# Four graph layers on one core: every engine loop written out as straight code

### What is the reference?

```python
def _L0_gnn_ref(x, adj, mask, weight, w_ih, w_hh, b_ih, b_hh):   # 5 steps of a gated convolution
    A = (adj != 0).astype(x.dtype); h = x
    for l in range(weight.shape[0]):
        m = jnp.einsum('bnd,de->bne', h, weight[l])
        agg = jnp.einsum('bij,bid->bjd', A, m)
        h = _gru_cell(agg, h, w_ih, w_hh, b_ih, b_hh)
    return h * mask[..., None]
# _L1_gnn_ref: two normalised graph convolutions (128 -> 256 -> 128, relu) on each of 5 groups of nodes,
#              weighted and added up
# _L2_gnn_ref: graph attention: leaky scores, masked softmax over 128 nodes, attention @ Wh, norm, exact GELU
def _L3_gnn_ref(h_e, adj, ...):                                   # one node after the other
    def step(h, i):
        x = jnp.take(h_e, i, axis=1); row = jnp.take(norm_adjT, i, axis=1)
        x_par = jnp.einsum('bj,bjd->bd', row, h)
        r, z = sigmoid of (x @ W_ioux.T + b_ioux + x_par @ W_iouh.T + b_iouh), split in two
        hc = jnp.tanh(x @ W_coux.T + b_coux + x_par * r @ W_couh.T + b_couh)
        h_new = z * x_par + (1.0 - z) * hc
        h = jax.lax.dynamic_update_slice(h, h_new[:, None, :], (0, i, 0))
        return (h, None)
    h_out, _ = jax.lax.scan(step, h_e, jnp.arange(n))
    return h_out
x = _layernorm(x + _L0_gnn_ref(...)); x = _layernorm(x + _L1_gnn_ref(...))
x = _layernorm(x + _L2_gnn_ref(...)); x = _layernorm(x + _L3_gnn_ref(...))
```

### What does the change do?

Each loop of an engine becomes a Python loop, so that the builder writes its body out once per turn, with constants in place of the register. The order of the instructions, their shapes and their semaphores stay. The same edit is made in all 21 places; three of them:

```diff
@@ layer 0, all five engines
         def pairs(eng, body):
 
             body(0)
-            with eng.Fori(1, PAIRS - 1) as it:
+            for it in range(1, PAIRS - 1):
                 body(it)
             body(PAIRS - 1)
@@ finishing stage, ScalarE
-            with act.Fori(0, ROUNDS) as it:
+            for it in range(0, ROUNDS):
                 for s in range(2):
                     part = hn[:, bass.ds((it * 2 + s) * CHUNK, CHUNK), :]
                     nc.scalar.activation(part, part, ACT.Gelu).then_inc(gelu_ready, 1)
@@ scan, VectorE (ScalarE, GpSimd and TensorE alike)
             dve.sem_inc(added, 1)
-            with dve.Fori(0, P // SPAN) as span:
+            for span in range(0, P // SPAN):
                 dve.wait_ge(inverse_in, span * 16 + 16)
...
```

More of the change, by code:

```diff
@@ L619, in _ @@
             sp.dma_start(dram["inverse_n"], node_degree[:]).then_inc(inverse_stored, 16)
-            with sp.Fori(0, ROUNDS) as it:
+            for it in range(0, ROUNDS):
                 for s in range(SLOTS):
@@ L663, in _ @@
             nc.gpsimd.memset(ones_q[:], 1.0).then_inc(ones_set, 1)
-            with pool.Fori(0, ROUNDS) as it:
+            for it in range(0, ROUNDS):
                 for s in range(SLOTS):
@@ L700, in _ @@
             nc.vector.tensor_tensor(b2w[:], b2[:], weight[:], ALU.mult).then_inc(fuse_ready, 1)
-            with dve.Fori(0, ROUNDS) as it:
+            for it in range(0, ROUNDS):
                 for s in range(SLOTS):
@@ L761, in _ @@
             pe.wait_ge(w_in, 32)
-            with pe.Fori(0, ROUNDS) as it:
+            for it in range(0, ROUNDS):
                 for s in range(SLOTS):
@@ L1144, in _ @@
             normalise(0)
-            with act.Fori(1, ROUNDS) as it:
+            for it in range(1, ROUNDS):
                 normalise(it)
@@ L1402, in lay_rows @@
                                    ps[:, TURN, half * 2 * P:(half + 1) * 2 * P]).then_inc(h_nm_ready, 1)
-            with act.Fori(0, P // SPAN) as span:
+            for span in range(0, P // SPAN):
                 nc.scalar.copy(adj_span[:], adj[:, :, bass.ds(span * SPAN, SPAN)]).then_inc(span_copied, 1)
@@ L1444, in _ @@
             builds = {p * S + s + half: (pair, half) for (p, s), pair in when.items() for half in range(2)}
-            with pool.Fori(0, P // SPAN) as span:
+            for span in range(0, P // SPAN):
                 for n in range(SPAN):
@@ L1646, in _ @@
             spreads_behind = {1: {3: (1,), 4: (2,)}, 2: {3: (1, 2), 4: (3, 4), 5: (6, 7)}}
-            with pe.Fori(0, P // SPAN) as span:
+            for span in range(0, P // SPAN):
                 for chunk in range(8):
```

### What did one profiled run look like?

One profiled execution on the slowest core, in us unless ns is written; L12 is line 12 of the kernel. 1 busy time (PEld: TensorE's weight loads), 2 busy tenths in 40 slices (PEclk: granted clock), 3 DMA queues, 4 the chain that ended last, 5 costly groups with the idle time before them and its releaser, 6 DMA issues. The chain is left out here.

```text
span 1415.3 us, 25334 instructions
## 1 busy us (share of the span) xinstructions
PE 1128.2 (80%) x7716; PEld 791.6 (56%) x7716; DVE 924.8 (65%) x2891; ACT 531.3 (38%) x1234; POOL 542.8 (38%) x785
## 2 busy tenths in 40 slices
PE   8999999999999995899928663055966875886793
PEld 5565656566665653899926552044644654564561
DVE  3676868677676764126266777625777776776776
ACT  3444444444444441131304443762332332332331
POOL 2343333343343431002033666623543552552653
PEclk9999999999999995565658776556566566565555
DMA  4020201011010001100010000273433353344221
GB/s 133 1 65 1 64 0 64 18 46 50 15 64 0 20 1 58 32 0 0 0 71 30 30 0 0 49 283 125 105 95 117 87 113 118 87 84 147 53 62 45
DMA packets 53060, 82.56 MB, mean 58 GB/s; under 512 B 14903, under 2 KB 27591, under 8 KB 52455
## 3 DMA queue, kind: packets, MB, share of 16 engines
q1 hardware_dynamic: 50374, 80.43, 20.1%
q10 hardware_dynamic: 2592, 0.97, 0.3%
HBM read 58.24 MB, written 8.81 MB: 47 GB/s over the span
## 5 line engine op out<-in xcount | busy, mean ns | idle before, releaser
L294 POOL TENSOR_TENSOR zh<-z,h 128x512 f32<-128x512 f32 x64 | 95.2, 1488 | 245.0 <-ACT z L237 245.0
L1619 PE MATMUL ps<-x_near,wh 128*32 128x64 f32 x2048 | 78.0, 296 | 57.4 <-DVE x_near L1504 54.7
L375 DVE SCALAR_TENSOR_TENSOR n_pre<-ps,b_hh,r 128x512 f32<-128x512 f32 x80 | 59.6, 745 | 83.9 <-ACT r L235 83.3
L1415 ACT ACTIVATE ps<-ps,bias 128x64 f32<-128x64 f32 x128 | 37.1, 290 | 178.1 <-PE ps L1619 178.1
L235 ACT ACTIVATE r<-ps,b_rz 128x512 f32<-128x512 f32 x80 | 55.0, 687 | 118.4 <-PE ps L504 118.4
L385 DVE TENSOR_TENSOR n<-n,z 128x512 f32<-128x512 f32 x80 | 70.4, 880 | 43.9 <-ACT n L247 43.1
L1619 PEld LDWEIGHTS ps<-x_near,wh 128*32 128x32 f32 x2048 | 49.3, 149 | 87.6 <-DVE x_near L1504 80.2
L1454 POOL TENSOR_TENSOR x_near<-x_near,coefs 128x64 f32<-128x64 f32 x124 | 40.3, 325 | 143.5 <-DVE x_near L1536 73.1
L1470 POOL TENSOR_TENSOR sums<-sums,far 128x256 f32<-128x256 f32 (+7 forms) x116 | 88.0, 759 | 17.2 <-DVE sums L1562 17.2
L237 ACT ACTIVATE z<-ps,b_rz 128x512 f32<-128x512 f32 x80 | 55.0, 688 | 82.2 <-PE ps L508 82.2
L504 PE MATMUL ps<-agg_sb,w_both 128*128 128x512 f32 x160 | 83.0, 600 | 0.0
(11 more groups left out here) (216 smaller groups left out, 2773.8 us busy)
## 6 DMA issues: line engine op xcount, KB each, us to landing
coefs<-near_coefs SPq DMA_DIRECT2D x16, 320.0 KB, 7.1
coefs<-near_coefs SPq DMA_DIRECT2D x16, 288.0 KB, 7.3
h_in<-in_x_fm SPq DMA_DIRECT2D x16, 256.0 KB
x_rows<-in_x_nm SPq DMA_DIRECT2D x16, 256.0 KB
adj<-in_adj_nm SPq DMA_DIRECT2D x16, 256.0 KB, 8.9
X<-in_x_nm SPq DMA_DIRECT2D x8, 512.0 KB, 4.3
x_in<-X SPq DMA_DIRECT2D x16, 256.0 KB, 2.4
staged<-X SPq DMA_DIRECT2D x8, 512.0 KB, 3.4
```

Of the source, the lines that this page charges most:

```text
L294: nc.gpsimd.tensor_tensor(zh[:, s, :], z[:, s, :], src[:, s, :], ALU.mult).then_inc(zh_ready, 1)
L375: nc.vector.scalar_tensor_tensor(out=n_pre[:, s, :], in0=ps[:, HN[s], :], scalar=b_hh[:, 2:3], in1=r[:, s, :], op0=ALU.add, op1=ALU.mult). ...
L1619: one = nc.tensor.matmul(ps[rows, bank, column], wh[:, which, rows], moving, start=False, stop=True, skip_group_check=True)
```

### What were the times without the change?

| what | value |
|---|---|
| measured time, median of 3 runs | 1416.15 us (1415.11 to 1417.57) |
| profiled execution's own time, its span | 1417.21 us, 1415.3 us |
| busy of the span | PE 1128.2 (80%), DVE 924.8 (65%), POOL 542.8 (38%), ACT 531.3 (38%) |
| instructions counted | 25334 |
| instruction fetches by DMA | 49 packets of 0.80 MB, 45 packets of 0.36 MB |
| DMA share of 16 engines | 20.1% on the main queue |
| layer 0; layers 1 and 2 with the finish; scan | to about 560; 560 to 946; 946 to 1415 us |

### Did it help?

New time over old: 0.9848, so faster.

The kernel after takes 1394.92 us (median of 4 runs, 1393.21 to 1395.44), against 1415.89 us before (median of 4 runs, 1415.11 to 1417.57). The ratio is 0.9848, 95% interval 0.9831 to 0.9865. The profiled execution of the kernel after has a span of 1393.4 us, that of the kernel before 1415.3 us: 21.9 us less. A ratio with an interval is the one on record for the runs and can differ a little from the quotient of the two medians beside it.

The account below looks back on a forecast made before the run. It took TensorE to bound layer 0, VectorE's idle to show at the scan's turns and ScalarE to pace the finishing stage: 1416.2 - 11 - 3.8 - 1 = about 1400 us, range 1386 to 1411 us.

Parts of the forecast that it names:

- a fetch of the loop body anew: Scan turns: VectorE's idle, 13.7 us over three turns, read as fetching its loop body anew, which straight code fetches ahead.
- 11 us were forecast: Three scan turns: 13.7 us of VectorE idle, less about 1.3 us in two of them, gives about 11 us gain.
- the subtraction of 1.3 us in two turns: Scan turns: about 1.3 us taken off the idle in two turns, as TensorE was not yet done.
- 3.2 of 4.41 us lay on the path: Scan turn: TensorE finished the copied group at 1073.75, so 3.2 us of VectorE's idle delay transposes and first node.
- The table loads of the finishing stage: Finishing stage: four GELU rounds each begin with a 1.28 us load; written out, one should do, saving 3.8 us.
- ScalarE is the pacemaker: Finishing stage: ScalarE sets the pace, so three table loads saved were counted as 3.8 us of time.
- TensorE's pause of 8.5 us at the same turns: Scan turns: TensorE idles 8.5 us but gets little back, as its next matmuls wait for block rows by DMA.
- Constants in place of register arithmetic: Scan nodes: constants ahead of each wait may save about 1 us in all over 128 serial nodes.
- The 10 ns per node: Scan: assumed saving on each of 128 serial nodes from constants ahead of each wait, about 1 us in all.
- Layers 0 to 2: Nothing expected in layer 0, bound by TensorE, nor much in layers 1 and 2, where VectorE runs without a gap.
- The feared stalls of straight code in TensorE: Layer 0: 3 us stalls on seven pairs, one for each of four spans, add 33 us, about 1433; slower 0.08.

### Why was the prediction right in its time and wrong in two of its terms?

The main cause of the gain is one idle of VectorE. In the kernel before, VectorE sat idle 4.41, 4.83 and 4.51 us after each of the three backward branches of its loop over the spans of the scan, 13.7 us in all, while the first node of the next span waited for its copy. With this one loop written out and the other twenty kept, the kernel took 1396.5 us against 1413.7 us, ratio 0.9875 (0.9833 to 0.9916). The whole change has 0.9848 (0.9831 to 0.9865). With the other three loops of the scan written out and VectorE's kept the ratio was 1.0004.

- **The place and the kind of the gain: right.** The prediction put most of it at the turns of the scan, in VectorE, and called it a fetch of the loop body anew. Instructions were fetched inside the idle, and with VectorE's loop written out alone one of the instruction queues carried 35 packets instead of 45. The idle vanished with the branch alone. With two spans in each turn it was there once, 3.8 us, at the one branch left. Added loops of memsets on VectorE turned in 0.41 to 0.46 us with bodies of 120 and 240, and in 2.9 to 3.7 us with bodies of 360 and more. The scan's body has 653 instructions in the built program, 159 of them for semaphores; the longest of VectorE's other loops has 206, and the kernel before shows no idle without a releaser above 0.3 us in any of them. The Trainium skill, page "Runtime: NRT & Kernel Launch", section "Instruction fetch mechanics", says that a taken branch whose target is outside the two pages held at the time forces a fetch before execution goes on; by that rule short bodies turn free and long ones stall, and the traces agree. It gives 256 instructions to a page, so that a body of 360 would lie within two, while the body of 360 stalled and the memsets paused every 128; there the measurement decides. What sets the length of one stall, 2.9 to 3.7 us behind the memsets and 3.8 to 4.9 us in the scan, where other transfers filled the DMA engines, stays open.
- **Its size: 11 us were forecast, 17.0 came.** The step that failed is the subtraction of 1.3 us in two turns, and the claim that 3.2 of 4.41 us lay on the path because TensorE finished the copied group at 1073.75. The copy reads the second group, which was complete in the run of 64 matmuls that ended at 1072.2, before VectorE was through with its norm at 1072.5; in the other two turns that run was over 2.3 and 0.6 us before VectorE was free. So the whole 13.7 us lay on the path. Another 2.9 us came behind it, between the copy and the first node, which the sum had at nothing: in the first turn TensorE worked this stretch at a granted clock of 1.00, where behind an idle of 3.9 us it had 0.65, and the stretch was 1.0 us shorter; in the other two it had 1.00 in place of 0.50 and 0.51.
- **The table loads of the finishing stage: 3.8 us were forecast, nothing came.** The step that failed is that ScalarE is the pacemaker there. With its two loops alone written out, three loads of 1.28 us went and its first scaling came 3.4 us sooner after the first load, but the ratio was 0.9998 (0.9979 to 1.0017). The first staged copy, which the transposes wait for, stands in SyncE's queue behind 32 small transfers: 22.4 us after the first load in place of 22.2. Of the table loads in the scan, which the prediction did not have, seven of eight went as well, all off the path, and the one left came onto it and cost 1.5 us in the first node.
- **TensorE's pause of 8.5 us at the same turns: rightly left out.** With VectorE's loop alone written out the pause stayed and the turns took 54.3 us; with all four loops of the scan written out it went and they took 54.2. TensorE's next matmuls wait for the rows of the block by DMA; that wait grew from 1.3 to 3.9 us in the first turn as the pause went. With VectorE's loop kept and the other three written out the turns were 4.5 us shorter, but the nodes 4.8 us longer, and the time did not fall.
- **Constants in place of register arithmetic: 1 us was forecast, none is shown.** The 10 ns per node behind it had no row of the trace. The 128 nodes took 353.8 us after and 356.7 before, but 356.3 with the four loops of the scan alone written out and 356.2 in the kernel after with the loops of memsets added behind it, whose scan is the same. The node times go with TensorE's granted clock, whatever the kind of loop; which of the two drives the other is not shown: 89.3, 88.1, 89.0 and 90.3 us at 0.57, 0.61, 0.58 and 0.54 before; 91.2, 86.9, 87.4 and 88.3 us at 0.54, 0.68, 0.63 and 0.59 after.
- **Layers 0 to 2: right that little comes.** Layer 0 ended 0.5 us sooner, which is less than traces with the same code in layer 0 differ by (1.1 us), and the first node of the scan started 2.0 us sooner. The feared stalls of straight code in TensorE did not come: between 20 and 545 us it is busy 512.6 us in both kernels.

The two errors, 6 us too little and 4 us too much, and 3 us of nodes and 2 us of earlier layers that the sum did not have or had as 1, give about the difference between 1400 and 1394.9 us. That the two errors had opposite signs was luck; had the table loads alone been left out, the sum would have been 9 us too high.

### What carries over to other kernels?

Look at each backward branch for the engine's first instruction behind it: if it idles there with no releaser, and something waits for it, write out that engine's loop and leave the others. A loop whose body is short turns nearly free (0.41 to 0.46 us with 240 memsets or fewer), and its code stays small. Where ScalarE's loop is written out, look where the table load that is left comes to lie. Before counting saved work as saved time, follow what the next stage waits for; in a queue of transfers the one that is needed can stand behind thirty-two that are not.

### What did the runs show that I had not expected?

- A turn of a VectorE loop costs 0.41 to 0.46 us with 240 memsets in its body and 3.5 to 3.7 us with 360; the lengths between were not tried. From 360 on, the pause at the turn does not grow with the body: 2.9 us at 480 and at 600, though a second pause of 1.6 to 1.8 us came with 600, and 3.8 us for the double body of the scan.
- Straight code of very short instructions is not free either: 128 memsets of 28 ns each are followed by a pause of 0.32 us, 8% of that stream. In the scan, where instructions take 0.2 to 0.9 us, the idle of VectorE without a releaser is at most 0.2 us a time outside the turns.
- VectorE's idle at the turn was 4.1 to 4.9 us in the two kernels whose other engines loop as well, and 3.8 to 4.0 us in the two in which only VectorE loops. Why is not shown.
- ScalarE loaded a table in each turn of the loop of the GELUs and two in each turn of the scan's, but none in the turns of layer 0. Written out, the four loads ahead of the GELUs became one and the eight of the scan became one.
- A short idle of TensorE can cost twice: 3.9 us of waiting, and then 1 us more, as the stretch behind it ran at a granted clock of 0.65 instead of 1.00. In one of ten turns, with an idle of 3.6 us, the clock stayed at 1.00.
